# GpSimd pauses its splitting of the expert weights after eleven of sixteen parts, until VectorE has built the keys of the index search

### Which function is being tuned?

```python
probs = softmax(xf @ switch_w + switch_b)
prob_max, routes = max(probs, -1), argmax(probs, -1)
sort_idx = lexsort((-prob_max, routes))          # by expert, then by probability
...
keep = rank < capacity                           # capacity = int(1.25 * N / E)
h = gelu(einsum('ecd,edf->ecf', buf[:E], w1) + b1)
o = einsum('ecf,efd->ecd', h, w2) + b2
y = where(keep, o[routes, dest_c], xf)
out = y * prob_max
```

### Which lines change?

Before its twelfth part (number 11, counted from 0), GpSimd waits for a new semaphore, d_key. VectorE raises it with the last of the three passes that build the keys, and itself waits on that semaphore instead of on the one that its chain used before. No computation is added or removed, and the order within each engine stays. In the kernel `parts` has 16 entries and EXPERTS is 8, so `len(parts) - EXPERTS + 3` is 11.

```diff
+        d_key = sem("d_key")
...
             for n, (high, low, weights) in enumerate(parts):
                 gp.wait_ge(a_split, n + 1)
+                if n == len(parts) - EXPERTS + 3:
+                    gp.wait_ge(d_key, 1)
                 nc.gpsimd.tensor_tensor(cut(low), weights, high, ALU.subtract).then_inc(g_split, 1)
...
             v.memset(MID[:, :], float(1 << (IDX_STEPS - 1)))
-            link(v.scalar_tensor_tensor(KEY, KEY, float(SKIP), GE, ALU.add, ALU.add))
+            v.scalar_tensor_tensor(KEY, KEY, float(SKIP), GE, ALU.add, ALU.add).then_inc(d_key, 1)
+            dve.wait_ge(d_key, 1)
             with dve.Fori(0, IDX_STEPS // 7) as n:
```

### Where does the old version spend its time?

How to read it: one execution, slowest core, us unless ns; L and a number is a source line. 1 busy time by engine, 2 the same in 40 slices (tenths; PEclk the granted TensorE clock), 3 DMA queues, 4 the chain that set the end, 5 groups by cost and what they waited for, 6 DMA issues and landing times.

```text
span 1498.5 us, 48603 instructions
## 1 busy us (share of the span) xinstructions
PE 1330.6 (89%) x15791; PEld 1197.5 (80%) x15792; DVE 1106.8 (74%) x3727; ACT 672.7 (45%) x1306; POOL 612.7 (41%) x1101
## 2 busy tenths in 40 slices
PE   5699999999999999999999998100599999999996
PEld 4688888888888888888888887100599999999996
DVE  5467777777777777777777774688588888888885
ACT  0356455465564554645645543050244444444442
POOL 7123333333333433333334331275155555555554
PEclk9799999999999999999999998555699999999999
DMA  6122212212222122222221210660011111111111
GB/s 166 51 55 65 64 49 69 63 49 66 60 64 67 45 71 60 56 64 56 67 65 44 71 40 23 144 191 0 6 45 43 42 43 43 41 41 42 40 44 30
DMA packets 69834, 87.91 MB, mean 59 GB/s; under 512 B 14537, under 2 KB 59668, under 8 KB 69803
## 3 DMA queue, kind: packets, MB, share of 16 engines
q1 hardware_dynamic: 60972, 71.07, 18.4%
q0 software_dynamic: 8832, 16.45, 3.5%
HBM read 53.02 MB, written 18.44 MB: 48 GB/s over the span
## 4 chain that ended last, share of the span: by engine, by line
PE 78%; DVE 8%; issue 7%; ACT 3%; SPq 2%; DVEq 1%; DMA 0%; POOL 0%; POOLq 0%; ACTq 0%
PE HX L1165 13%; PE G L882 10%; PE G L920 8%; PE ST L983 6%; PE YX L1188 6%; PE Y L997 5%; PE ST L975 4%; PE TX L1176 4%; PE YX L1194 4%; PE ST L942 3%; ACT PR L699 3%; DVE MX L1367 3%; PE G L867 3%; PE G L868 2%; PE ST L950 2%
## 5 line engine op out<-in xcount | busy, mean ns | idle before, releaser
L1367 DVE TENSOR_REDUCE MX<-ST 108x4 f32<-108x468 f32 x288 | 167.3, 635 | 18.4 <-PE ST L950 14.3
L699 ACT ACTIVATE PR<-ST 117x1296 f32<-117x1296 f32 x96 | 120.1, 1251 | 133.2 <-PE ST L983 133.2
L882 PE MATMUL G<-WEH,imgH 121*108 121x194 f32 x512 | 141.6, 277 | 0.3 <-DVE WP L1302 0.3
L848 ACT CAST HTH<-TX 128x384 fp32r<-128x384 f32 x176 | 75.7, 481 | 132.7 <-PE TX L1176 132.7
L997 PE MATMUL Y<-V,PR 117*54 117x17 f32 x4608 | 132.5, 203 | 0.5 <-DVE ysb L1385 0.5
L882 PE MATMUL G<-WEH,imgL 121*108 121x194 f32 x512 | 132.6, 259 | 0.0
L882 PE MATMUL G<-WEL,imgH 121*108 121x194 f32 x512 | 132.6, 259 | 0.0
L997 PEld LDWEIGHTS Y<-V,PR 117*54 117x54 f32 x4608 | 123.0, 130 | 11.9 <-issue 0.7
L607 POOL TENSOR_TENSOR imgL<-img,imgH 121x1568 fp32r<-121x1568 f32 x32 | 113.5, 3546 | 30.1 <-DVE XN L1344 30.0
L572 POOL TENSOR_TENSOR gpause<-neghalf 128x1 f32<-128x1 f32 x120 | 23.1, 193 | 248.8 <-DVE TK L1460 152.8
L836 ACT ACTIVATE HS<-HX 128x768 f32<-128x768 f32 x89 | 72.3, 812 | 114.1 <-PE HX L1165 114.1
(11 more groups left out here) (253 smaller groups left out, 3717.5 us busy)
## 6 DMA issues: line engine op xcount, KB each, us to landing
img<-in_x SPq DMA_DIRECT2D x32, 741.1 KB
scratch<-dispatched SPq DMA_DIRECT2D x92, 102.0 KB, 1.9
V<-VT SPq DMA_DIRECT2D x32, 258.2 KB
W<-in_w SPq DMA_DIRECT2D x4, 1152.0 KB
W<-in_w SPq DMA_DIRECT2D x8, 576.0 KB, 9.7
V<-VT SPq DMA_DIRECT2D x32, 129.1 KB
WS<-in_wtok SPq DMA_DIRECT2D x5, 726.0 KB
V<-VT SPq DMA_DIRECT2D x32, 100.4 KB
```

The costliest lines, as they stand in the source:

```text
L699: nc.scalar.activation(PR[:, j % 2, :, :, :, :, :].rearrange("p m o g s q -> p m (o g s q)"), ST[0:KW, :, 0:8 * QB], ACT.Exp).then_inc(a_e ...
L882: mm(G[0:HT, 1, PLACE * j:PLACE * j + D + 2], cut(a[:, k, HT * j:HT * j + HT]), cut(w[:, k, :]), start=(k == 0 and a is imgH and w is WEH) ...
L1367: v.tensor_reduce(M[:, u, :, r, :], ST[0:2 * QB, r, 0:4 * KW].rearrange("p (t g k) -> p t g k", t=2, g=2), AX_X, ALU.max, negate=True).the ...
```

### What were the times without the change?

| | before |
|---|---|
| median of three runs | 1495.21 us (1489.28 to 1507.41) |
| profiled execution | 1500.27 us |
| its span | 1498.5 us |
| PE busy | 1330.6 us (89%) |
| DVE (VectorE) busy | 1106.8 us (74%) |
| ACT (ScalarE) busy | 672.7 us (45%) |
| POOL (GpSimd) busy | 612.7 us (41%) |
| chain that ended last, by engine | PE 78%, DVE 8%, issue 7%, ACT 3% |

### What happened to the run time?

The edit saved 0.78% of the run time.

The median is 1488.70 us (20 runs, 1478.31 to 1495.46) against 1497.26 us for the kernel before (20 runs, 1487.17 to 1507.41). The ratio is 0.9922, with a 95% interval of 0.9897 to 0.9948: faster, by 0.5 to 1.0%, and so within 2%. The ratio is the quotient of the means of the 20 runs; that of the medians is 0.9943.

What follows compares the result with a forecast made beforehand. Between the two stages VectorE's searches were taken to set the time, with TensorE and the expert stage waiting. 12.9 us off the chain, with perhaps 0.1 us for semaphores, gave 1495.2 - 12.8 = 1482.4; expected 1482.5 us, between 1475 and 1491.

Steps and rivals of the forecast that it cites:

- the 15.47 us of the first pass: First key pass, between the two stages: read as unable to start during GpSimd's eight splits, then needing some 0.4 us.
- the gain would be 12.9 us in the chain: Key passes: the first would end at about 1018.6 instead of 1031.5 us, taking 12.9 us off the chain.
- the end of the eleventh part: GpSimd, three W2 splits done: it would stop at 1018.19 us, and the first pass end at about 1018.6.
- the five moved splits: Beside the index search: 12.9 us of splits from about 1020.6 to near 1034, with the search not slowed.
- The rival: Index search: moved splits hold up VectorE's small operations, giving back all 12.9 us, leaving 1496 us; no separate chance given.
- the expert stage would move forward as a whole: Expert stage, which waits for the limits: it should move forward as a whole, with its clock unchanged.
- VectorE can't start while GpSimd is at work: First key pass: VectorE got in when GpSimd waited for a semaphore; the new pause is the same kind of wait.
- the base: Time of the whole kernel before, 1495.2 us, from which the forecast took 12.8 us.

### Why was the prediction right, and what was off?

The main cause of the measured gain is that VectorE's three passes that build the keys can't run beside GpSimd's splits of the weights (the subtractions that form the low parts), and get in earlier when GpSimd has a pause in its program. In the kernel before, the three passes took 17.42 us, of which the first pass stood held for 15 us: it began during the third of the eight splits of W2 and ended behind the eighth. With the change they took 5.22 us. That is 12.2 us less, and the profiled spans differ by 11.3 us; the rest is +1.5 us ahead of the first search and -0.6 us in all the other stretches together. With the new semaphore kept on VectorE's side and GpSimd's pause left out, the passes took 16.56 us and the kernel's time was 1.0021 of that before (0.9986 to 1.0056).

The Trainium skill, in the page "SBUF — State Buffer", section "Who interferes with whom", says that VectorE and GpSimd share a pair of ports that one instruction holds alone for its whole length, that a tensor_scalar in a two-port mode contends for it with GpSimd, and an operation with two inputs in SBUF with a GpSimd instruction that reads SBUF, and that the accumulating form of tensor_scalar does not enter those modes. The traces agree in who is held and who is not: the plain first pass was held for 15.47 us, with the first pass put into its accumulating form it took 1.01 us beside a split, and the second pass, with two tensors, was then held for 14.45 us. No row names the mode that the plain pass ran in, nor the ports.

Point by point:

- That the 15.47 us of the first pass were a wait for the eight splits that GpSimd ran without a gap was right. It ended 0.42 us after the last of them. With the pause moved to after nine parts, so that no split ran, the same pass took 0.62 us.
- That the gain would be 12.9 us in the chain was right within 0.7 us, though two misses of 1.1 and 0.5 us partly cancel in it: the passes shrank by 12.2 us and the keys were ready 12.3 us earlier, counted from the first search. The prediction let the first pass wait for the end of the eleventh part, at 56.7 us from the first search. It went otherwise: the first pass got in between the tenth and the eleventh part and took 0.91 us, the second was held for the eleventh part, 3.28 us, and GpSimd stopped at 57.8 us. It stopped 1.1 us later than reckoned, because the splits of W2 had begun 0.8 us later against the search in that execution and because the first pass, let in between, took some 0.3 us of their time. About half of this came back, because one pass fewer was left to run behind the stop.
- That the five moved splits would cost nothing was right: the search steps beside them came every 1.99 us, the index search up to the limits took 28.91 us (28.94 before), and GpSimd was idle for 18.07 us behind them. The rival, that they hold up VectorE's small operations and give all 12.9 us back, would have shown there. Even with seven splits moved, the index search and the stretch behind kept their lengths (28.96 and 436.2 us).
- That the expert stage would move forward as a whole was right: from the limits to the end it took 435.63 us against 436.12, and the mean granted clock between 1070 and 1480 us was 1.00 against 0.99.
- That VectorE can't start while GpSimd is at work and gets in when GpSimd stops for a semaphore was right in its effect and too simple as a mechanism. With the pause moved to after fifteen parts GpSimd never stood still, since the keys were ready before it reached the wait, and yet the three passes were let in between splits, 5.4 us of gain in the chain. With waits of the same form that were already met, none was let in at a boundary between splits and the passes took 16.69 us. So it isn't the standing still alone: a wait that is not yet met, a few splits ahead in GpSimd's program, was enough. Each of these two is one run and its trace.
- The time itself, 1482.5 us predicted and 1488.70 us measured, is off by 6.2 us, half of the gain that was forecast, and lies inside the range of 1475 to 1491 us, which was made wide for the scatter. 2.1 us of it are the base, since 1495.2 us was the median of three runs and 20 runs gave 1497.26 us. The other 4.2 us are the difference between the 12.8 us forecast and the 8.6 us by which the medians differ. The ratio stands for 11.7 us (7.8 to 15.4), which contains the 12.8, so the scatter of the runs is enough to account for the 4.2 us. Where the scatter lies can be seen: in the profiles of the kernels before and after and of the six that were tried the first search began anywhere from 956.22 to 971.44 us, though they are the same up to there, while the first search, the index search and the last stretch stayed within 0.1, 0.4 and 3 us. The execution that came latest to it shows a mean granted clock of TensorE of 0.96 of full speed in the second half of the attention stage (475 to 950 us) and the earliest one 0.98, but two that came to it at 962.99 and 963.00 us also show 0.98 and 0.96. Over whole executions the two go together: of 19 runs of the kernel before, the six longest (1502.26 to 1509.27 us) show 0.931 to 0.934 and the ten shortest (1490.23 to 1498.67 us) 0.939 to 0.943. That the clock makes the scatter wasn't tested.

What stays open is why a wait ahead makes the difference. Counted from the rows at 2.58 us a split, the first pass got in with one, two and three splits still to run ahead of the open wait (pauses after eleven, thirteen and fifteen parts), and at the boundary that it missed there were four. So in these traces an open wait up to three splits ahead was enough and one four ahead was not, the latter at a single boundary. In the kernel before, GpSimd's program also has a wait that isn't met behind the sixteenth part, the wait for the limits, and no pass got in at the last three boundaries in front of it. That wait stands in front of a register load and not of a split; whether this is the reason was not tried.

### What carries over to other kernels?

When VectorE has a few wide passes on the critical path and GpSimd has a row of long operations with slack behind them, look for a VectorE instruction whose duration is a multiple of its neighbours' and that ends with GpSimd's row: it can be a wait that counts as busy time. A semaphore that puts GpSimd's remaining operations behind those passes brought 12 of 17 us back here at no cost that the traces show, as long as they still fit beside operations that GpSimd doesn't hold up; the earlier the pause, the more came back in the chain (5.4, 8.2, 12.3 and 14.8 us with the pause after fifteen, thirteen, eleven and nine parts), up to the pause that lets GpSimd stop before the passes begin. Changing the form of one pass was not enough here, because the next one reads two tensors and the hold moved to it.

### What did the runs show of the hardware that was not expected?

A pass that was held did not get its turn between two of GpSimd's splits, although each of them is an instruction of its own: in the four kernels where no split had an unmet wait (the one before, one with only VectorE's side of the change, one with second waits that were already met, one with the first pass in its accumulating form) it got in at none of the five boundaries and was on record for 14.45 to 15.47 us. In the three kernels that pause after eleven, thirteen and fifteen parts it got in at the next boundary or the one after it, and took 0.91, 2.62 and 5.44 us. The rows of GpSimd show it as well, since the splits that let a pass in are recorded as longer (minimum, median and maximum in ns of the eight splits of W2; first the kernel that pauses after fifteen parts, then the one whose second waits were already met):

```profile
L638 POOL TENSOR_TENSOR W2HL<-W,W2HL x8: 2618/2628/3327, 1018.8 to 1038.5; 128x1152 fp32r<-128x1152 f32 x8
```

```profile
L638 POOL TENSOR_TENSOR W2HL<-W,W2HL x8: 2599/2602/2609, 1011.2 to 1029.2; 128x1152 fp32r<-128x1152 f32 x8
```

The page "SBUF — State Buffer" of the Trainium skill, in the same section, says that whoever issues first gets the ports for the whole instruction. By that rule alone the held pass, issued during one split, would go ahead of the next; without an open wait ahead the traces show it behind five more, so here the measurement decides: the rule as stated does not cover a row of GpSimd instructions.
